# Two attention blocks on 8 cores: the load of the small vectors moves from SP's queue to ScalarE's

**Profiler page.** The page is one execution under the profiler, slowest core; times in us unless marked ns, Lnnn a source line. Parts: engine busy times, 40 slices in busy tenths (PEclk is TensorE's granted clock), DMA queues, the critical chain, the costliest instruction groups (busy, mean ns, idle before and its releaser), DMA issues.

```text
span 81.6 us, 1526 instructions; the slowest of 8 cores (78.6 to 81.6 us)
## 1 busy us (share of the span) xinstructions
PE 63.9 (78%) x618; PEld 53.9 (66%) x618; DVE 53.7 (66%) x122; ACT 28.1 (34%) x49; POOL 23.6 (29%) x37
## 2 busy tenths in 40 slices
PE   0876959483599999999999999999999789981000
PEld 0866835341499999597888799799998365761000
DVE  0326497999594333434969966699899891697930
ACT  6000092950046008211005105129994803003820
POOL 6400238989200000000001602001976640003700
PEclk9999999999555799999999999999999999999555
DMA  0998996000000000000000000000000000000165
GB/s 23 259 175 152 334 330 269 4 0 0 0 0 8 0 0 0 8 4 0 0 0 0 0 8 0 0 0 0 0 0 8 0 0 8 0 0 0 70 259 185
DMA packets 2166, 4.29 MB, mean 53 GB/s; under 512 B 368, under 2 KB 368, under 8 KB 2160
## 3 DMA queue, kind: packets, MB, share of 16 engines
q1 hardware_dynamic: 2160, 4.20, 17.3%
HBM read 3.15 MB, written 1.05 MB: 52 GB/s over the span
## 4 chain that ended last, share of the span: by engine, by line
PE 53%; DVE 20%; DMA 8%; issue 6%; POOL 3%; ACT 3%; SPq 2%; DVEq 0%; POOLq 0%
PE psum L393 15%; PE psum L259 10%; DMA vecs<-vectors 8%; PE psum L343 6%; DVE xn_lo L533 4%; DVE gn_raw L489 3%; PE psum L299 3%; PE psum L369 3%; PE psum L324 2%; PE psum L382 2%; PE psum L306 2%; PE psum L290 2%; SPq L192 2%; PE psum L414 2%; POOL gn_rstd L807 2%
## 5 line engine op out<-in xcount | busy, mean ns | idle before, releaser
L807 POOL TENSOR_TENSOR gn_rstd<-gn_var,half_neg 128x1 f32<-128x1 f32 x6 | 3.8, 625 | 39.5 <-DVE gn_var L507 39.5
L393 PE MATMUL psum<-w_hi,yn_hi 128*128 128x256 f32 x32 | 9.3, 292 | 0.0
L393 PE MATMUL psum<-w_lo,yn_hi 128*128 128x256 f32 x32 | 9.0, 280 | 0.0
L393 PE MATMUL psum<-w_hi,yn_lo 128*128 128x256 f32 x32 | 9.0, 280 | 0.0
L222 PE MATMUL psum<-avg_x 128*128 128x128 f32 x34 | 6.9, 378 | 0.0
L222 PEld LDWEIGHTS psum<-avg_x 128*128 128x128 f32 x34 | 6.4, 283 | 0.1
L533 DVE TENSOR_TENSOR xn_lo<-xn,xn_hi 128x512 fp32r<-128x512 f32 x4 | 6.3, 1594 | 0.1
L393 PEld LDWEIGHTS psum<-w_hi,yn_hi 128*128 128x128 f32 x32 | 6.0, 188 | 0.2
L393 PEld LDWEIGHTS psum<-w_lo,yn_hi 128*128 128x128 f32 x32 | 6.0, 188 | 0.0
L393 PEld LDWEIGHTS psum<-w_hi,yn_lo 128*128 128x128 f32 x32 | 6.0, 188 | 0.0
L489 DVE BATCH_NORM_STATS2 gn_raw<-xs 128x6 f32<-128x512 f32 x4 | 2.8, 689 | 4.9 <-DMA xs<-x 4.9
(11 more groups left out here) (126 smaller groups left out, 165.3 us busy)
## 6 DMA issues: line engine op xcount, KB each, us to landing
xs<-x SPq DMA_DIRECT2D x4, 256.0 KB, 4.4
out<-result SPq DMA_DIRECT2D x4, 256.0 KB, 2.3
w<-w_qkv SPq DMA_DIRECT2D x1, 768.0 KB, 8.9
w<-w_kv SPq DMA_DIRECT2D x2, 256.0 KB, 7.2
w0q<-w_q SPq DMA_DIRECT2D x1, 256.0 KB, 7.5
p<-w_proj SPq DMA_DIRECT2D x1, 256.0 KB, 7.9
wo<-w_out SPq DMA_DIRECT2D x1, 256.0 KB, 8.1
vecs<-vectors SPq DMA_DIRECT2D x1, 8.0 KB, 6.5
```

The source lines that it names most:

```text
L393: mm = pe.matmul(kv_bank(g, t), lhsT=y_part[:, c, tile(t)], rhs=w_part[:, c, g * KV:(g + 1) * KV], start=c == 0 and t % 2 == 0 and y_part ...
L807: pool.tensor_tensor(gn_rstd[:, s, c:c + 1], gn_var[:, s, c:c + 1], half_neg[:, :], ALU.pow).then_inc(gn_rstd_ready[s][c], 1)
```

**Timings so far.**

| | before |
|---|---|
| time, median of 3 runs | 83.19 us (83.18 to 83.64) |
| span of the profiled execution, slowest core (core 4) | 81.6 us |
| spans of the 8 cores in it | 78.6 to 81.6 us |
| mean granted TensorE clock, core 4 / all cores | 0.919 / 0.919 to 0.974 |
| PE busy | 63.9 us (78%) |
| DVE busy | 53.7 us (66%) |
| ACT busy | 28.1 us (34%) |
| POOL busy | 23.6 us (29%) |
| vectors' load in the chain that ended last | 8.0% of the span |

**Reference program.**

```python
def block0(x, gn_w, gn_b, qkv_w, proj_w, proj_b):
    xn = group_norm(x, 32 groups, gn_w, gn_b)
    q, k, v = split(einsum('oc,bchw->bohw', qkv_w, xn))   # 8 heads of 32
    att = einsum('bhdn,bhen->bhde', softmax(k, axis=-1), v)
    out = einsum('bhde,bhdn->bhen', att, q)
    return x + proj_w @ out + proj_b

def block1(x, gn1_w, gn1_b, w_qkv, w_out, b_out, gn2_w, gn2_b):
    xn = group_norm(x, 8 groups, gn1_w, gn1_b)
    q, k, v = split(w_qkv @ xn)
    q, k = softmax(q over positions), softmax(k over the 32 of a head)
    out = w_out @ (context(k, v) applied to q) + b_out
    return x + group_norm(out, 8 groups, gn2_w, gn2_b)
```

**Modification.** The load of `vecs` is taken out of SP's queue, where it was the fifth, and is issued by ScalarE as that engine's first instruction. Its tile, its source and the wait on VectorE stay.

```diff
@@ @block.sync
             for c in range(CH):
                 for j in range(NJ):
                     sp.dma_start(xs[:, c, chunk(j)], x[c, :, chunk(j)]).then_inc(x_loaded[c][j], 16)
-            sp.dma_start(vecs[:, :, :], vectors).then_inc(vecs_loaded, 16)
             for c in range(CH):
                 sp.dma_start(w0[:, c, :], w0_kv[:, c, :]).then_inc(w0_loaded[c], 16)
@@ @block.scalar
+            act.dma_start(vecs[:, :, :], vectors).then_inc(vecs_loaded, 16)
             act.wait_ge(w0_loaded[0], 16)
             act.activation(w0_hi[:, 0, :], w0[:, 0, :], ACT.Copy).then_inc(w0_hi_ready, 1)
```

**Forecast.** The prediction took the opening to be bound by loads, then a chain VectorE, GpSimd, VectorE, TensorE, with first weights capping the gain: 83.19 - 0.24 = 82.95 us. It predicted 82.9 us, range 82.1 to 83.5 us.

**Outcome.** The edit saved 0.64% of the run time.

The changed kernel took 82.84 us (median of 20 runs, 82.23 to 83.51) against 83.42 us for the kernel before, timed beside it (median of 20, 82.99 to 84.42). The ratio is 0.9936, with a 95% interval of 0.9912 to 0.9959: about 0.53 us (83.42 x 0.0064), faster by 0.6%. The profile shows single executions, and both kernels vary by over 1 us between executions. The medians are of all executions, while the ratios leave out those in which the cores of one die ran over 1% longer at a lower clock, or which took over 1.5% more than the fastest; one of the experiments has too few left for a ratio.

A forecast was written before the change was run, and what follows sets the result against it.

The forecast's parts named there:

- Where the gain comes from: Opening, first group normalisation: the vectors' load, landing at 9.15 us, kept VectorE idle 1.69 us; moving it frees that wait.
- The load lands near 3 to 4 us: Vectors' load at the head of an idle queue: lands near 3 to 4 us instead of 9.15 us, before it is wanted.
- The first half's chain moves ahead by about 1.69 us: Opening: first half's variance, rstd, scale and xn_hi about 1.69 us earlier, xn_hi ending near 9.5 instead of 11.15 us.
- The first weights are the cap: First matmuls also need w_hi, done at 10.91 us, so TensorE starts at 11.05 instead of 11.29 us.
- The weights land no earlier, and with them up to 0.7 us would be gained: SP's queue: weights issued 0.43 us earlier but landing as before; if also landing earlier, gain up to 0.7 us (82.5 us).
- The sum of 0.24 us: Whole kernel: TensorE's earlier start, with everything later following, takes 0.24 us off 83.19 us, giving 82.95 us.
- The clock as the way to a slower kernel: Low-clock stretch from 20.4 us: one more slice costs about 1.0 us, giving 84.0 us; slower by over 1% had chance 0.08.

**Why the prediction was right, and which of its terms were off.**

**Where the gain comes from: right, and it is the main cause.** The kernel got faster by 0.6% (ratio 0.9936, interval 0.9912 to 0.9959) because VectorE no longer waits for the 8 KB of vectors, which stood in the opening's chain. In two traces of the kernel before, this wait was 0.69 and 1.49 us on the mean of the eight cores; in both traces of the changed kernel it is 0. The chain on the core that ended last begins with the vectors' load before the change (6.49 us, landing at 9.15 us) and with the first weights after it (8.20 us). Two runs with one edit each bear it out. With the vectors still on ScalarE's queue, but issued only after x's third chunk had landed, the first group variance slipped by 5.5 us and the kernel by 5.4 us. With the vectors early but the issue of the first weights held back to about 3.8 us (3.13 us before the change), the gain was all there (ratio 0.9932, interval 0.9897 to 0.9966). Not excluded is a small addition from the weights no longer having the vectors' packets ahead of them in SP's queue; a run that put such packets back gave no usable time.

**The load lands near 3 to 4 us: right.** It was issued at 0.80 us and took 2.9 to 3.4 us over the cores, so it landed at 3.7 to 4.2 us.

**The first half's chain moves ahead by about 1.69 us, with xn_hi (the rounded normalised x) done near 9.5 us: off.** The 1.69 us was read on one core, the slowest of one execution; the mean wait in that execution was 0.69 us. And the step passed over two rows of VectorE's order, which the timeline of the kernel before has on core 4:

```profile
6.80 0.69 DVE L489 BATCH_NORM_STATS2 gn_raw<-xs 128x6 f32<-128x512 f32 x1
...
9.44 0.68 DVE L489 BATCH_NORM_STATS2 gn_raw<-xs 128x6 f32<-128x512 f32 x1
```

The statistics of x's third chunk stand ahead of the variance and those of its last chunk ahead of the scale. Over two traces of each kernel the variance came 0.85 us earlier, and xn_hi ended at 10.5 us on the mean (10.49 and 10.57), where 10.73 and 11.42 us had been.

**The first weights are the cap: half right.** On 7 of 16 cores (two traces of the changed kernel) TensorE's first matmul followed w_hi (the rounded first weights), against at most 3 of 16 before; on the other 9 it followed xn_hi, behind the statistics of x's last chunk. With the load and rounding of the first weights split, so that the part needed first was ready 0.5 us sooner (9.89 against 10.36 us), TensorE started at 11.04 us on the mean, as in the changed kernel (11.04 and 11.00 us). But the earlier w_hi brought GpSimd's w_lo (the rounding remainder of the weights) beside xn_hi on four of the eight cores, where xn_hi then took 0.88 to 1.02 us instead of 0.55 us.

**The weights land no earlier, and with them up to 0.7 us would be gained: no earlier landing was shown.** ScalarE's first rounding started at 9.73 and 9.94 us after the change, at 9.69 and 10.48 us before it, and at 9.70 us with the issue of the weights held back. Two traces of one kernel differ by up to 0.79 us here, so an effect of a few tenths could hide in them.

**The sum of 0.24 us: too small a term.** Measured were 0.53 us (83.42 x 0.0064; by the interval 0.34 to 0.73 us). The term was taken from one core in an execution with short waits; a second execution of the kernel before had more than twice the mean wait. The term also has a slip in it: it let TensorE start 0.14 us after w_hi, which is the step from xn_hi; after w_hi it started within 0.05 us (11.51 to 11.56 us on the slowest core after the change), which would have made the term 0.33 us. TensorE's first matmul moved by 0.23 us between the means of two traces each, but those two traces of before differ by 0.72 us, so they can't show how the other 0.3 us came about. That part stays open. That the predicted 82.9 us lies so near the measured 82.84 us is partly luck, since two misses cancel: the sum was set on 83.19 us, the median of three runs, where twenty gave 83.42 us.

**The clock as the way to a slower kernel: it did not come.** The three slices at about half clock (of 40, from 20.4 us) were in the profiled execution after the change one at 0.5 and one at 0.7, on another core. Over many executions the mean granted clock was no higher after the change (0.944 and 0.948) than before it (0.950 and 0.951), so the clock did not make the gain. No run changed the clock alone.

**What to carry to other kernels.**

A small tensor that an early instruction needs should not be queued behind large ones; put its load on a queue whose engine is idle then, and as its first instruction. At the head of the queue that carries the critical input it cost more than it brought (0.7% slower), and on the other queue but issued late it was worst of all (6.5% slower), so both the place and the moment count. Before pricing a freed wait, look at the same wait on all cores, take the smaller of it and what the next inputs allow, and read the order of the engine that waited: here the statistics of two chunks of x stood around the step that was freed. Look, too, at what an input that comes earlier sets off on a third engine.

**What the runs showed of the hardware.**

A queue of its own is no fast lane. The same 8 KB load, on the same otherwise empty ScalarE queue, took 2.9 to 3.5 us when issued at 0.80 us and 6.1 to 9.6 us when issued at 5.4 to 8.3 us, with SP's loads of x and weights under way. Wherever in that stretch it was issued, it landed at 13.7 to 15.0 us, within 0.6 us of the landing of a 768 KB load that SP had issued at 4.5 to 5.6 us. The Trainium skill, in "DMA: Bandwidth & Descriptors", section "Issuing engines are not separate DMA queues", says that loads started by different engines end up on the same 16 DMA engines and that a second issuing engine saves only issue time; the late load is in line with it, since its own queue did not spare it up to 9.6 us. The Trainium skill, in "DMA: Bandwidth & Descriptors", section "Queues, rings and completion order", says that a DMA engine takes turns between the queues that have work; by that alone a few small packets would come through between the large ones, and the late load needed up to 9.56 us. Which step held it, no run here shows.

A small load ahead of a large one can cost more than its issue time. Put first on SP's queue it delayed the issue of x by 0.42 us (0.81 to 1.23 us), and the kernel was 0.7% (about 0.55 us) slower than before, although the vectors then landed after 1.8 us. The statistics of x's first chunk began 1.3 us later than before on the mean of the cores (4.91 us against 3.56 and 3.61 us). Why x's chunks came so much later was not separated further.

VectorE and GpSimd can slow each other. VectorE's first xn_hi (128x512 from SBUF) took 0.55 us alone, and 0.84 to 1.11 us on the 17 of 72 core timelines in which GpSimd's first w_lo (128x256) ran beside it for 0.56 us or more. Where w_lo began at least 0.12 us after xn_hi, xn_hi kept its 0.55 us and w_lo took up to 1.01 us; on all eight cores of the run with the late vectors, where it was done before xn_hi began, it took 0.72 us. What the two engines share there, no run shows.
